# A Perceiver block's second cross-attention: the first query group's softmax shift found in two phases and added by TensorE

### What does this kernel compute?

```python
scale = sqrt(128)                            # x: (1, 64, 128), ctx: (1, 6272, 128)
x = x + _L0_xattn_ref(ctx, ctx, _layernorm(x), ...)
x = x + _L0_attn_ref(_layernorm(x), ...)
x = x + _L0_ffn_ref(_layernorm(x), ...)
# the stage that the change is in (_L1_xattn_ref: 16 heads, d_k = d_v = 64)
qh = jnp.einsum('bqd,hdk->hbqk', q, w_q)     # q = _layernorm(x)
kh = jnp.einsum('bsd,hdk->hbsk', k, w_k)     # k = v = ctx
vh = jnp.einsum('bsd,hdv->hbsv', v, w_v)
scores = jnp.einsum('hbqk,hbsk->hbqs', qh, kh) / scale
attn = jax.nn.softmax(scores, axis=-1)
out = jnp.einsum('hbqs,hbsv->hbqv', attn, vh)
out = jnp.transpose(out, (1, 2, 0, 3)).reshape(batch, len_q, -1)
x = x + out @ proj_w.T + proj_b
x = x + _L1_attn_ref(_layernorm(x), ...)
x = x + _L1_ffn_ref(_layernorm(x), ...)
```

### What does the change do?

The first group's maximum is taken in two phases. The first four strips give a maximum and a shift for the first two blocks; the maximum over all 13 strips gives the shift for the others. All 13 strips go through the two strip banks with a maximum by VectorE for each, and ScalarE copies none. The sums of the first two blocks go to a bank of their own (5), are copied to SBUF, and are joined at the normalisation after a multiplication by the exponential of the difference of the two maxima. For all six blocks of the first group TensorE adds the shift, with two products of 512 columns for each block (`first_shifted`), where VectorE added it for five of six; `shifted` of VectorE begins at position 6. The folded value weights' last two copies (`fold_copy(4, 5)`) stand behind the copy of the first queries instead of ahead of it, in other banks. The later queries of heads 2 to 9 are copied by ScalarE instead of VectorE; those of the last six heads come at position 5 instead of 3. Group 1's strips begin at position 2 instead of 0 and come up to four in a block.

```diff
@@ -292,8 +292,9 @@
-        pair = ctx32[:, 0].bitcast(f16).rearrange("p t d -> p (t d)").rearrange("p (s k) -> p s k", s=2)
-        best = ctx32[:, 1, 0:4].bitcast(f16).rearrange("p t d -> p (t d)")
+        shift0 = ctx32[:, 0, 0:1].bitcast(f16).rearrange("p t d -> p (t d)").rearrange("p (s q) -> p s q", s=2)
+        early4 = ctx32[:, 0, 1:3].rearrange("p t d -> p (t d)")[:, 0:D + 1]
+        m0 = ctx32[:, 0, 3, 0:4]
         cm = sb("cm", [128, 2, STRIPS])
...
@@ -364,6 +365,10 @@
             return bank[4 + p % 2 if p < PAIRS - 1 else 5 - t][:, 256 * t:256 * t + 256]
+
+        def sums_at(n, t):
+
+            return bank[5][:, 0:256] if n < EARLY_BLOCKS else sums4(pair_of(n), t)
...
@@ -705,11 +712,18 @@
                     both = bank[4 + p % 2][:, :].rearrange("q (t n) -> q t n", t=2)
-                    own(v.reciprocal(rden4[:], both[:, :, D]))
-                    if p:
+                    if p == 0:
+                        dve.wait_ge(sig("factor"), 1)
+                        dve.wait_ge(sig("early4"), 1)
+                        own(v.scalar_tensor_tensor(early4, early4, m0[:, 3:4], both[:, 0, 0:D + 1], ALU.mult, ALU.add))
+                        v.reciprocal(rden4[:, 1:2], both[:, 1, D:D + 1])
+                        own(v.reciprocal(rden4[:, 0:1], early4[:, D:D + 1]))
+                    else:
+                        own(v.reciprocal(rden4[:], both[:, :, D]))
                         dve.wait_ge(sig("u4T_ps"), 2 * p)
                     for t in range(2):
-                        ins = v.tensor_scalar(u4[:, t, :], both[:, t, 0:D], rden4[:, t:t + 1], None, ALU.mult)
+                        sums = both[:, t, 0:D] if p or t else early4[:, 0:D]
+                        ins = v.tensor_scalar(u4[:, t, :], sums, rden4[:, t:t + 1], None, ALU.mult)
                     ins.then_inc(sig("u4"), 1)
...
@@ -728,44 +742,32 @@
-            def compare(i):
-
-                dve.wait_ge(sig("first_copied"), 2 * i + 2)
-                if i > 1:
-                    dve.wait_ge(sig("compared"), i - 1)
-                v.tensor_tensor(best[:], best[:], pair[:, i % 2], ALU.max).then_inc(sig("compared"), 1)
-
-            strip_max(0, cm[:, 0, 0:1], 128)
-            for i in range(3):
-                strip_max(i + 1, cm[:, 0, i + 1:i + 2])
-            compare(1)
-            strip_max(4, cm[:, 0, 4:5])
-            compare(2)
-            dve.wait_ge(sig("strip_max"), FIRST)
-            v.reduce_max(m4[:, 1:2], cm[:, 0, 0:FIRST], AX)
-            compare(3)
-            dve.wait_ge(sig("compared"), 3)
-            own(v.tensor_tensor(best[:, 0:512], best[:, 0:512], best[:, 512:1024], ALU.max))
-            own(v.reduce_max(m4[:, 0:1], best[:, 0:512], AX))
-            own(v.scalar_tensor_tensor(m4[:, 0:1], m4[:, 0:1], UP, m4[:, 1:2], ALU.mult, ALU.max))
-            v.tensor_scalar(shiftcols[:], m4[:, 0:1].broadcast_to([128, 128]), -1.0 / UP, HEADROOM * ROOT,
-                            ALU.mult, ALU.add).then_inc(sig("shiftcols"), 1)
-            dve.wait_ge(sig("qk4_ps"), 2)
-            later = bank[QUERY_BANKS[1]][:, 0:QUERIES[1][1] - QUERIES[1][0]]
-            v.tensor_scalar(qk_hi[:, slice(*QUERIES[1])], later, QK_UP, None, ALU.mult).then_inc(sig("qk4_hi"), 1)
+            def first_shift(phase, strips):
+
+                for i in strips:
+                    strip_max(i, cm[:, 0, i:i + 1], strip_width(i))
+                dve.wait_ge(sig("strip_max"), strips[-1] + 1)
+                own(v.reduce_max(m0[:, phase:phase + 1], cm[:, 0, 0:strips[-1] + 1], AX))
+                v.tensor_scalar(shift0[:, phase, :], m0[:, phase:phase + 1].broadcast_to([128, 128]), -1.0 / UP,
+                                HEADROOM * ROOT, ALU.mult, ALU.add).then_inc(sig("shift0"), 1)
+
+            first_shift(0, range(4))
+            first_shift(1, range(4, STRIPS))
+            v.tensor_tensor(m0[:, 2:3], m0[:, 0:1], m0[:, 1:2], ALU.subtract).then_inc(sig("gap"), 1)
             shift_rows(0)
-            v.tensor_scalar(qk32[:, slice(*QUERIES[1])], later, QK_UP, None, ALU.mult).then_inc(sig("qk4_32"), 1)
             for n, (kind, g, b) in enumerate(POSITIONS):
-                if kind == "block" and b == 0:
+                due = [x for x in STREAM[n] if x == (g, STRIPS) and b == 0 and kind == "block"]
+                for x in due:
+                    shift_rows(g)
+                if kind == "block" and b == 0 and g:
                     dve.wait_ge(sig("strip_max"), strip_number(g, STRIPS) + 1)
-                if n == 1:
+                if n >= CHUNKS:
                     shifted(n)
-                    strips_done(0)
-                elif n > 1:
-                    shifted(n)
-                if n:
-                    strips_done(n)
+                strips_done(n, due)
+                if n == EARLY_BLOCKS + 1:
+                    dve.wait_ge(sig("weighted_lo"), EARLY_BLOCKS)
+                    v.tensor_copy(early4, bank[5][:, 0:D + 1]).then_inc(sig("early4"), 1)
                 if kind == "rest":
...
@@ -1043,7 +1046,6 @@
             a.preload_act_table(ACT.Exp)
-            fold_copy(4, 5)
...
@@ -1061,10 +1063,10 @@
                 for j in range(units_in(n)):
-                    if n:
-                        act.wait_ge(sig("shifted4"), units_before(n) + j + 1 - units_in(0))
+                    if n >= CHUNKS:
+                        act.wait_ge(sig("shifted4"), units_before(n) + j + 1 - units_before(CHUNKS))
                     else:
-                        act.wait_ge(sig("scores4"), j + 1)
+                        act.wait_ge(sig("scores4"), units_before(n) + j + 1)
                     width = min(512, width_of(n))
...
@@ -1087,14 +1089,7 @@
             queries4(0)
-            for i in range(8):
-                half = i % 2
-                if i == 6:
-                    act.wait_ge(sig("compared"), 1)
-                act.wait_ge(sig("first_scores"), i + 1)
-                at = slice(512 * half, 512 * half + 512)
-                a.activation(pair[:, i // 2 % 2, at] if i > 1 else best[:, at], bank[FIRST_BANKS[i]][:, :], ACT.Copy,
-                             scale=1.0 / UP).then_inc(sig("first_copied"), 1)
+            fold_copy(4, 5)
             act.wait_ge(sig("heads4_ps"), 1)
...
@@ -1106,6 +1101,11 @@
                 exponentials(n)
+                if n == 0:
+                    queries4(1)
+                if n == 3:
+                    act.wait_ge(sig("gap"), 1)
+                    a.activation(m0[:, 3:4], m0[:, 2:3], ACT.Exp, scale=SOFT).then_inc(sig("factor"), 1)
                 if n == LATE_QUERIES:
...
@@ -1433,13 +1431,12 @@
-            busy(2, 3)
-            fold4(10, 11, 12, 13)
             busy(1, 3)
-            fold4(14, 15, 16)
+            fold4(10, 11, 12, 13, 14, 15, 16, 17)
+            busy(4, 3)
             pe.wait_ge(*after("xn4"))
             nc.tensor.transpose(bank[2][:, 0:64], xn[:], ident[0:64, 0:64]).then_inc(step("xnT4_ps"), 1)
-            fold4(17)
+            busy(1, 3)
             pe.wait_ge(*after("xnT4"))
...
@@ -1486,12 +1485,14 @@
-            def copied_strip(i):
-
-                if i >= 3:
-                    pe.wait_ge(sig("first_copied"), 1 + max(k for k in range(i) if FIRST_BANKS[k] == FIRST_BANKS[i]))
-                mm(bank[FIRST_BANKS[i]][:, :], qk_hi[:, 0:GROUP], ctxT[:, 512 * i:512 * i + 512],
-                   start=True, stop=True).then_inc(sig("first_scores"), 1)
+            def first_shifted(n):
+
+                phase = int(n >= EARLY_BLOCKS)
+                pe.wait_ge(sig("ident_up"), 1)
+                pe.wait_ge(sig("shift0"), phase + 1)
+                for j in range(units_in(n)):
+                    mm(bank[2 * (n % 2) + j][:, :].rearrange("p (t q) -> p t q", q=GROUP), shift0[:, phase, :],
+                       over(ident_up[:], 4), start=False, stop=True).then_inc(sig("scores4"), 1)
...
@@ -1578,25 +1582,15 @@
             queries(0, 0, 1)
+            pe.wait_ge(*after("ident16"))
+            first_halves(1, 2)
             pe.wait_ge(sig("qk4_hi"), 1)
-            pe.wait_ge(*after("ident16"))
-            strip_scores(0, 0, STRIPS - 1)
-            strip_scores(1, 0, 8)
-            copied_strip(0)
-            copied_strip(1)
-            strip_scores(2, 0, 9)
-            copied_strip(2)
-            first_halves(1, 2)
-            strip_scores(3, 0, 10)
-            copied_strip(3)
-            copied_strip(4)
-            strip_scores(4, 0, 11)
-            copied_strip(5)
-            copied_strip(6)
-            first_halves(3, 4)
-            copied_strip(7)
-            first_halves(5, 6, 7)
-            pe.wait_ge(sig("first_copied"), 8)
+            strip_scores(0, 0, 0)
+            strip_scores(1, 0, 1)
+            first_halves(3, 4, 5)
+            strip_scores(2, 0, 2)
+            first_halves(6, 7)
+            strip_scores(3, 0, 3)
             pe.wait_ge(sig("qk4_lo"), 1)
...
@@ -1605,32 +1599,42 @@
                     scores4(n)
```

(99 more changed lines are left out.)

### What did one profiled run look like?

How to read it: one execution, slowest core, us unless ns; L and a number is a source line. 1 busy time by engine, 2 the same in 40 slices (tenths; PEclk the granted TensorE clock), 3 DMA queues, 4 the chain that set the end, 5 groups by cost and what they waited for, 6 DMA issues and landing times.

```text
span 259.6 us, 7719 instructions
## 1 busy us (share of the span) xinstructions
PE 248.1 (96%) x3299; PEld 205.2 (79%) x3299; DVE 192.8 (74%) x438; ACT 166.3 (64%) x327; POOL 130.0 (50%) x82
## 2 busy tenths in 40 slices
PE   7998699999899999999999999999999999999996
PEld 6766545556577999998999998999999999994383
DVE  4797955646489888889878899878888964564663
ACT  4796624465766666656657777756665757784472
POOL 0388000110108586665786997866666866750020
PEclk9999979999899999999999999999999999999999
DMA  6997058000000000000000000000000000000000
GB/s 192 407 344 282 4 166 270 14 0 3 0 0 4 3 0 3 3 3 3 0 3 5 3 3 0 4 3 3 3 0 3 4 3 3 3 0 3 1 3 5
DMA packets 4380, 11.34 MB, mean 44 GB/s; under 512 B 933, under 2 KB 1589, under 8 KB 4090
## 3 DMA queue, kind: packets, MB, share of 16 engines
q1 hardware_dynamic: 4056, 10.58, 11.9%
q10 hardware_dynamic: 290, 0.27, 0.4%
HBM read 10.82 MB, written 0.03 MB: 42 GB/s over the span
## 4 chain that ended last, share of the span: by engine, by line
PE 78%; DVE 14%; ACT 4%; issue 1%; DMA 1%; DVEq 0%; ACTq 0%
PE bank L1160 9%; PE bank L1510 8%; PE bank L1555 8%; PE bank L1512 8%; PE bank L1511 8%; PE bank L1540 8%; PE bank L1542 8%; PE bank L1471 7%; DVE ctxT_lo L471 2%; PE bank L1576 2%; PE bank L1732 1%; DVE cm L491 1%; DVE cm L653 1%; DMA x<-in_x 1%; DVE acc L512 1%
## 5 line engine op out<-in xcount | busy, mean ns | idle before, releaser
L910 POOL TENSOR_TENSOR prob<-prob 128x1024 f16<-128x1024 f32 (+1 forms) x50 | 102.0, 2043 | 41.0 <-ACT prob L1072 40.9
L1070 ACT ACTIVATE prob<-bank 128x512 f16<-128x512 f32 (+1 forms) x100 | 59.2, 592 | 50.7 <-DVE bank L687 47.5
L687 DVE TENSOR_TENSOR bank<-bank,shift 128x512 f32<-128x512 f32 x94 | 65.0, 699 | 25.6 <-PE bank L1512 24.5
L1510 PE MATMUL bank<-qk_hi,ctxT_hi 128*128 128x128 f16 x388 | 69.9, 220 | 0.1
L1512 PE MATMUL bank<-qk_hi,ctxT_lo 128*128 128x128 f16 x388 | 69.9, 220 | 0.0
L1511 PE MATMUL bank<-qk_lo,ctxT_hi 128*128 128x128 f16 x388 | 69.9, 219 | 0.0
L653 DVE TENSOR_REDUCE cm<-bank 128x1 f32<-128x512 f32 (+1 forms) x96 | 58.6, 648 | 3.4 <-PE bank L1471 3.3
L1072 ACT ACTIVATE prob<-bank 128x512 f32<-128x512 f32 (+1 forms) x100 | 59.5, 595 | 0.0
L1540 PE MATMUL bank<-ctx_hi,prob 128*128 128x129 f16 x392 | 49.7, 220 | 0.0
L1542 PE MATMUL bank<-ctx_lo,prob 128*128 128x128 f16 x392 | 49.6, 219 | 0.0
L1542 PEld LDWEIGHTS bank<-ctx_lo,prob 128*128 128x128 f16 x392 | 38.4, 98 | 4.6
(11 more groups left out here) (397 smaller groups left out, 375.0 us busy)
## 6 DMA issues: line engine op xcount, KB each, us to landing
w<-in_ctx SPq DMA_DIRECT2D x4, 512.0 KB, 7.6
w<-in_w SPq DMA_DIRECT2D x2, 1024.0 KB
ctx<-in_ctx SPq DMA_DIRECT2D x2, 256.0 KB, 4.7
ctx<-in_ctx SPq DMA_DIRECT2D x1, 512.0 KB, 5.6
wv<-in_L_attn_Wv SPq DMA_DIRECT2D x1, 512.0 KB, 10.1
w<-in_w SPq DMA_DIRECT2D x2, 256.0 KB, 2.7
ew<-in_ew SPq DMA_DIRECT2D x1, 512.0 KB
w<-in_wq4n SPq DMA_DIRECT2D x1, 512.0 KB, 10.6
```

What stands on the lines that cost most here:

```text
L687: v.tensor_tensor(o, o, over(shift4[:, g % 4, :], 4), ALU.add).then_inc(sig("shifted4"), 1)
L910: g.tensor_tensor(pl4[:, s, 0:width], P[:, s, 0:width], ph4[:, s, 0:width], ALU.subtract).then_inc(sig("prob4_lo"), 1)
L1070: a.activation(ph4[:, s, at], bank[2 * s + j][:, 0:width], ACT.Exp, scale=SOFT).then_inc(sig("prob4_hi"), 1)
L1510: mm(o, ctxT_hi[:, tile, :], qk_hi[:, at], start=(i == 0), stop=False)
```

### How fast was the old version?

| what | value |
|---|---|
| median of 3 runs | 263.2 us (261.05 to 263.68) |
| profiled execution, its own time | 261.4 us |
| its span in the trace | 259.6 us |
| TensorE (PE) busy | 248.1 us, 96% |
| TensorE weight loads (PEld) busy | 205.2 us, 79% |
| VectorE (DVE) busy | 192.8 us, 74% |
| ScalarE (ACT) busy | 166.3 us, 64% |
| GpSimd (POOL) busy | 130.0 us, 50% |
| mean granted clock of TensorE | 0.987 |

### What was expected?

TensorE was taken to bound the main pass from about 85 us. Gains of 2.6 and 0.8 to 1 us less 2.1 us of products gave about 1.4 us, up to 2.9; predicted 261.2 us, range 258.9 to 263.8.

### What happened to the run time?

Run time went up by 1.4%.

The changed kernel took 266.6 and 266.1 us where the kernel before had a median of 263.1 us over four runs; the ratio of the undisturbed runs is 1.0142, with a 95% interval of 1.0074 to 1.021. It is slower, outside the range of 258.9 to 263.8 us and on the other side of it. Its median over all four runs, 268.7 us, is higher, since two of them (270.8 us) ran at a lower mean clock, and these the ratio leaves out. The profiled execution took 266.6 us, its span is 264.8 us against 259.6.

A forecast was written before the change was run, and what follows sets the result against it.

The forecast's parts named there:

- the first shift would exist about 3 us after the first strips: Start of the first group: the shift needs four maxima of 0.6 us and should exist at about 71 us, first strips at 68.1.
- The gain from TensorE's unfilled time: Between 68.1 and 84.9 us: some 4.1 us unfilled or at half pace before, 1.5 left unfilled after, a gain of 2.6 us.
- the fold copies: Ahead of the first strips: two copies of 1.08 us leave the path, another gain of 0.8 to 1 us.
- the ten added products: First group's shift on TensorE: ten more 512-column products cost 2.1 us; VectorE's freed time gives nothing back where TensorE is the limit.
- should hardly wait again: Behind the first shift: TensorE has about 8 us of work while VectorE's further maxima take 5.4 us, so it hardly waits.
- the joining of the two phases lies in VectorE's slack: At the first group's normalisation: joining the two phases' sums falls in VectorE's idle time; no cost was counted.
- The forecast's way to a slower kernel: TensorE waits for 13 maxima and query copies, or group 1's strips come late: 2 us of stalls, 265 us; over 1% slower 0.10.
- VectorE's nine further maxima: Behind the first shift: VectorE's maxima of the remaining strips take 5.4 us, beside about 8 us of TensorE work.
- The clock: Granted clock, 0.71 from 70 to 74 us before: may stay up because TensorE no longer pauses, making the gain up to 2.9 us.
- the better case of 2.9 us: Whole kernel: a gain of up to 2.9 us instead of about 1.4, if the clock stays up.

### Why was the prediction wrong?

The main cause is a collision of VectorE with GpSimd, twice, on the path that sets the end. The change makes two small VectorE operations that read and write SBUF (the columns of the second shift, and the normalisation of the joined sums), and both fell on a running subtraction of GpSimd, the one that makes the low parts. They took 1.86 and 1.84 us, where the first takes 0.23 us with GpSimd still and an operation of the second's shape 0.29; each ended within 0.1 us of the subtraction, and TensorE stood behind both, for 1.7 and 0.7 us.

The effect is measured on the main pass of the second cross-attention, from VectorE's copy of the normalised rows ahead of the queries to its subtractions of the last low parts: 165.45 us before and 167.12 us changed. With GpSimd's subtraction merely made to wait for the second shift, the first operation was back at 0.23 us and the main pass 1.63 us shorter; with the sums joined in PSUM as well, the normalisation took 0.3 us and the main pass another 1.00 us less. That is 2.63 us, and it turns the main pass from 1.7 us longer than before to 1.0 us shorter (164.49 us). The two kernels measured 0.9947 (0.9907 to 0.9988) and 0.9883 (0.9791 to 0.9976) of the time before, where the changed kernel measured 1.0142 and, repeated, 1.0098 (1.0035 to 1.0161).

The Trainium skill, page SBUF — State Buffer, section "SBUF: two separate sides", states that VectorE, in a mode that uses two ports, and GpSimd lock a shared pair of SBUF ports for a whole instruction, so that the later one is blocked entirely; by that rule the trace agrees, with 1.86 us for an operation that alone takes 0.23. An operation of the same kind that began 0.06 us ahead of a subtraction took 0.23 us, which agrees too. The Trainium skill, page VectorE: DVE Perf Modes, section "Why PSUM operands drop a tier", states that an operand in PSUM rules out the mode with two ports; the normalisation from PSUM took 0.3 us beside a running GpSimd, which agrees.

Point by point:

- That the first shift would exist about 3 us after the first strips was right: it was made 3.4 us after them (74.61 - 71.24). Counted from the copy of the normalised rows, the first exponential came after 5.3 us (75.22 - 69.94) instead of 10.8 (77.20 - 66.42).
- The gain from TensorE's unfilled time was put at 2.6 us behind the first strips and 0.8 to 1 us ahead of them, from the fold copies, 3.4 to 3.6 us in all. Once the two collisions were taken out, it was 3.1 us: 0.96 us of net gain and 2.13 us for ten products at 0.213 us. TensorE's wait of 0.8 us for the first queries is gone, as forecast. So the term was mis-sized by little; the trace's records from 68.1 to 84.9 us (22 products of 512 columns, 114 of 128 or 129, 22 in float32) come to about 13.5 us at full clock by estimate, where 12.7 had been counted, and leave 3.3 us unfilled or at half pace instead of 4.1. Up to 1.7 us of the gain (half of 3.4 us at half pace) may be the clock and not the order, so whether the change, freed of the collisions, gains anything at an equal clock is open.
- That the ten added products cost their full 2.1 us fits: TensorE's work in the main pass, counted at full clock, rose by 2.13 us. Leaving eight of them out shortened the main pass by 0.3 us alone, and by 1.8 us once the 1.5 us are taken off that a new collision cost there; expected were 1.7. This rests on the correction.
- That TensorE "should hardly wait again" behind the first shift is the step that failed, with "the joining of the two phases lies in VectorE's slack". Both priced VectorE's operations by their durations alone, and took an engine with idle time to be one that is not in the way. The forecast's way to a slower kernel added 2 us of stalls, from the maxima or ScalarE's query copies, and ended at 265 us. The size was near (2.6 us), by luck, for the cause was another: neither of the two held TensorE up by over 0.4 us on its own. VectorE's nine further maxima took 5.8 us where 5.4 had been put, and the last ended at 82.20 us, just ahead of the long operation.
- The clock was right in direction. Where the first strips run it was 0.71 and 0.57 in the two profiles before and 1.00 in both after. What that is worth by itself was not measured, since the old order was never seen at full clock.
- The forecast time does not follow from the forecast gain: 1.4 us off the 263.2 us before is 261.8, and 261.2 leans towards the better case of 2.9 us. It does not change the outcome.

About 0.6% of the measured 1.0 to 1.4% is the main pass (1.7 of 263 us). In the profiled execution another 3.5 us were lost ahead of the first changed instruction, about 3 of them in the stage of the float32 expert products, where the granted clock stood at 0.60 from 60 to 66 us. In the second profile of the changed kernel that stretch had full clock and the copy came 2.3 us sooner, and a second profile of the kernel before had half pace there, from 56.7 to 63.5 us, so this is not tied to the change. Over eight profiles the copy came between 66.4 and 72.2 us, by code that is the same in all but for the order of the last filling products ahead of it. Whether the change also brings a lower clock to executions without a profile is not settled; the main pass alone lies within the repeated measurement's interval and just below the first one's.

### What carries over to other kernels?

Where GpSimd is half busy with long SBUF operations, a small VectorE operation from SBUF to SBUF on the critical path has to be priced at up to one whole GpSimd operation (here 2.1 us), not at its own 0.2 us. In this kernel it was kept clear by reading PSUM, or by letting GpSimd start behind it. Work moved to TensorE because VectorE is full costs its whole time where TensorE is the limit, so it must buy at least as much unfilled time. When two profiles differ ahead of the first changed instruction, measure the changed stretch between two common events before looking for a cause.

### What did the runs show of the hardware?

The long operations repeated to the nanosecond: 1.859 us and 1.837 us in both profiles of the changed kernel, though one had lost 2.3 us more by then. Between the same two events the main pass took 167.12 us twice, while whole executions of this kernel spread from 264.3 to 270.9 us. What differed between the two profiles was the granted clock and the stages ahead: with the clock at half from 58.0 to 64.8 us the float32 expert stage lost about 3 us. With the clock at half among the first strips the old order took 165.45 and 165.77 us.

Where blocks move by a microsecond or two, collisions move with them: three different VectorE operations (lines 751, 726 and 665 of the changed kernel) were hit in one variant or another, and the kernel before already had one of 1.06 us. That one shows that the wait need not end with the operation that it began under: it started under a subtraction and ended 0.09 us behind the short GpSimd operation that followed.

```profile
153.51 1.06 DVE L660 TENSOR_SCALAR shiftcols<-m 128x128 f16<-128x128 f32 x1
```

```profile
151.73 2.12 POOL L910 TENSOR_TENSOR prob<-prob 128x1024 f16<-128x1024 f32 x1
153.82 0.66 POOL L922 TENSOR_TENSOR acc<-w,acc 128x256 f16<-128x256 f32 x1
```
